# Moving two elementwise passes of a fused attention and feed-forward kernel from VectorE to ScalarE, with every engine's order of calls laid out again

### What is the reference?

```python
x = x + mlstm(layernorm(x), ctx, ctx)       # 4 heads of 128 features
x = x + ffn(layernorm(x))                   # 512 -> 2048 -> 512

# mlstm, per head: causal linear attention with gates
igate, fgate = concat([q, k, v]) @ kernels + biases
log_D = cumsum(log_sigmoid(fg))[s] - cumsum(...)[t] + ig[t]      (t <= s)
C = (q k^T / sqrt(128)) * exp(log_D - max)
h = C / max(|sum C|, exp(-max)) @ v
h = (h - mean(h)) * rsqrt(var(h) + 1e-6) * outnorm_weight        # the head norm
# ffn: activations rounded to 8 bits by their row's largest magnitude, weights to -1, 0, 1
```

### Which lines change?

1. `x_norm` moves from VectorE to ScalarE. It becomes one Identity activation with a scale per partition (`ra`) and a bias per partition (`nb`). GpSimd makes `nb = -mean * ra` in a third small instruction of `x_rstd`.
2. The mean subtraction of `x1_scale` moves to ScalarE as the new call `x1_less_mean`: `work = -1 * x + mean`, the negative of what it was. `xs` is made with -127 instead of 127 to match.
3. New waits protect the single buffers: `x1_stats` waits until the unit before has been through `x1_rstd` and `x1_less_mean`, `x1_rstd` waits for the `xs` of the unit before, and `x_stats` and `x_rstd` wait for the readers of the group before.
4. All call lists are written in another order, on all five engines, in the opening and in the iteration. `AT_ORDER` has scores of batch 2 ahead of the state product of batch 0. The opening's warming matmuls (`keep_warm`) are distributed differently, 139 instead of 135.

```diff
 AT_ORDER = [
-    ("scores0", 1), ("scores1", 1), ("num0", 0), ("state0", 0), ("scores2", 1), ("scores3", 1),
+    ("scores0", 1), ("scores1", 1), ("num0", 0), ("scores2", 1), ("state0", 0), ("scores3", 1),
...
@@ ScalarE
+            def x_norm(g, b, slot):
...
+                act.wait_ge(arstd, arstd_at)
+                if live(xn_T_at):
+                    act.wait_ge(xn_T, xn_T_at)
+                nc.scalar.activation(xn[:, b % 2:b % 2 + 1, :], xin[:, bass.ds(slot, 1), b, :], ACT.Identity,
+                                     bias=nb[:, b:b + 1], scale=ra[:, b:b + 1]).then_inc(xn_ready, 1)
+
+            def x1_less_mean(g, b, slot):
...
+                act.wait_ge(stat2, g * 4 + (b + 1))
+                nc.scalar.activation(work[:, b % 2:b % 2 + 1, :], xin[:, bass.ds(slot, 1), b, :], ACT.Identity,
+                                     bias=mv_2[:, 0:1], scale=-1.0).then_inc(x1_less, 1)
...
@@ ScalarE, iteration, around the head norm of batch 1
+                round_h(former, 2, 1)
+                x1_less_mean(now, 0, slot_now)
                 round_x(now, 0)
-                round_h(former, 2, 1)
+                silu(former, 3, 2)
+                norm_heads(now, 1)
+                silu(former, 3, 3)
                 exp_soft(coming)
-                norm_heads(now, 1)
...
@@ VectorE
-            def x_norm(g, b, slot):
...
-                V.tensor_scalar(xn[:, b % 2:b % 2 + 1, :], xin[:, bass.ds(slot, 1), b, :], mv_a[:, b, 0:1], ra[:, b:b + 1],
-                                ALU.subtract, ALU.mult).then_inc(xn_ready, 1)
...
             def x1_stats(g, b, slot):
...
+                if live(n_at):
+                    dve.wait_ge(rstd2, n_at)
+                    dve.wait_ge(x1_less, n_at)
...
-            def x1_scale(g, b, slot):
...
-                dve.wait_ge(stat2, n + 1)
-                V.tensor_scalar(work[:, b % 2:b % 2 + 1, :], xin[:, bass.ds(slot, 1), b, :], mv_2[:, 0:1], None, ALU.subtract).then_inc(dve_seq, 1)
...
+                dve.wait_ge(x1_less, n + 1)
...
@@ GpSimd, x_rstd
+                if live(xn_ready_at):
+                    pool.wait_ge(xn_ready, xn_ready_at)
...
+                G.tensor_scalar(nb[:, b:b + 1], mv_a[:, b, 0:1], ra[:, b:b + 1], -1.0, ALU.mult, ALU.mult).then_inc(arstd, 1)
...
@@ SyncE, iteration
+                store(oldest, 2)
+                load_x(coming, 2)
+                store(oldest, 3)
+                load_v(now, 3)
+                turn_h(former, 0)
                 spread_rows(now, 2)
-                turn_h(former, 0)
-                store(oldest, 2)
                 spread_rows(now, 3)
-                load_x(coming, 2)
...
```

655 lines of the change are left out of this document (341 added, 314 removed).

### What does the profiler show before the change?

How to read it: one execution, slowest core, us unless ns; L and a number is a source line. 1 busy time by engine, 2 the same in 40 slices (tenths; PEclk the granted TensorE clock), 3 DMA queues, 4 the chain that set the end, 5 groups by cost and what they waited for, 6 DMA issues and landing times.

```text
span 669.9 us, 12001 instructions
## 1 busy us (share of the span) xinstructions
PE 573.4 (86%) x3272; PEld 366.9 (55%) x3324; DVE 532.3 (79%) x1430; ACT 447.5 (67%) x693; POOL 320.2 (48%) x483
## 2 busy tenths in 40 slices
PE   8775497789889897999889898989889989879995
PEld 7775465466546654556546645656445655445441
DVE  4274666879898898898798897898898888988872
ACT  2667486665767676867668676867767786865651
POOL 4038853264653367274652476264653467145200
PEclk9997887899889898999799997999999998999998
DMA  8695203604534255422625255422644234421324
GB/s 332 247 382 205 111 1 110 174 15 92 179 101 122 47 158 151 115 63 72 182 78 141 47 158 153 113 60 71 183 102 118 63 69 136 111 48 37 91 62 110
DMA packets 100767, 80.52 MB, mean 120 GB/s; under 512 B 69248, under 2 KB 85760, under 8 KB 98176
## 3 DMA queue, kind: packets, MB, share of 16 engines
q1 hardware_dynamic: 100160, 79.71, 41.1%
q10 hardware_dynamic: 576, 0.44, 0.3%
HBM read 54.84 MB, written 8.52 MB: 95 GB/s over the span
## 4 chain that ended last, share of the span: by engine, by line
DVE 32%; PE 23%; issue 15%; ACT 14%; POOL 9%; DMA 4%; SPq 1%; DVEq 1%; ACTq 1%; POOLq 0%
PE GU L672 7%; PE AT L636 4%; DVE st_b L1361 4%; ACT work L948 4%; DVE FF L1431 3%; PE ACC L687 3%; POOL pb L1809 3%; DVE amax L1450 3%; PE AT L619 2%; ACT L925 2%; DVE q L1403 2%; DVE st L1389 2%; DVE work L1400 2%; DMA xin<-in_x 2%; PE AT L565 2%
## 5 line engine op out<-in xcount | busy, mean ns | idle before, releaser
L672 PE MATMUL GU<-WQ,xqT 128*128 128x512 bf16 x981 | 235.3, 387 | 11.4 <-DVE FF L1431 7.5
L672 PEld LDWEIGHTS GU<-WQ,xqT 128*128 128x128 bf16 x1024 | 100.8, 100 | 117.8 <-issue 11.3
L687 PE MATMUL ACC<-WQ,FF 128*128 128x512 bf16 x503 | 116.3, 382 | 12.7 <-DMA FF<-FF 12.2
L1431 DVE TENSOR_TENSOR FF<-FF,GU 128x512 f32<-128x512 f32 x128 | 86.6, 682 | 19.3 <-ACT FF L980 10.7
L980 ACT ACTIVATE FF<-GU,cgu 128x512 f32<-128x512 f32 x128 | 87.0, 687 | 17.9 <-PE GU L672 16.6
L687 PEld LDWEIGHTS ACC<-WQ,FF 128*128 128x128 bf16 x512 | 49.7, 98 | 74.2 <-issue 9.8
L988 ACT ACTIVATE FF<-FF,hs 128x1024 int16<-128x1024 f32 x64 | 72.0, 1141 | 27.2 <-DVE hs L1462 27.1
L948 ACT ACTIVATE work<-AT,pb 128x128 f32<-128x128 f32 x128 | 48.1, 457 | 45.9 <-POOL pb L1812 43.2
L1774 POOL TENSOR_TENSOR qw<-qT,bc 128x512 f32<-128x512 f32 x28 | 36.5, 1303 | 87.9 <-DMA bc<-gate_rows 85.5
L619 PE MATMUL AT<-vext,CT 128*128 128x129 f32 x256 | 54.6, 306 | 12.5 <-ACT gate_parts L886 7.5
L636 PE MATMUL AT<-vext,ku 128*128 128x129 f32 x224 | 35.7, 307 | 27.0 <-ACT work L948 27.0
(11 more groups left out here) (121 smaller groups left out, 1085.0 us busy)
## 6 DMA issues: line engine op xcount, KB each, us to landing
bc<-gate_rows SPq DMA_DIRECT2D x32, 512.0 KB, 5.0
xin<-in_x SPq DMA_DIRECT2D x32, 256.0 KB, 3.4
kT<-in_ctx_t SPq DMA_DIRECT2D x8, 1024.0 KB, 5.3
vext<-in_ctx SPq DMA_DIRECT2D x32, 256.0 KB, 4.5
out<-FF SPq DMA_DIRECT2D x32, 256.0 KB, 3.0
WQ<-in_w_gate SPq DMA_DIRECT2D x4, 1024.0 KB, 9.1
FF<-in_w_up SPq DMA_DIRECT2D x4, 1024.0 KB, 13.3
WQ<-in_w_down SPq DMA_DIRECT2D x2, 1024.0 KB, 8.1
```

Of the source, the lines that this page charges most:

```text
L672: last = nc.tensor.matmul(dst, xqT[:, b, P * k:P * (k + 1)], w[:, k, 512 * j:512 * (j + 1)], start=(k == 0), stop=(k == KC - 1))
L687: last = nc.tensor.matmul(ACC[:, :], hT[:, b % 2, P * k:P * (k + 1)], WD[:, 4 * place(2, k // 4) + k % 4, :], start=(k == 0), stop=(k == J ...
L1431: V.tensor_tensor(h[:, b % 2, 512 * j:512 * (j + 1)], sg[:, j % 2, :], GU[:, 2 * (j % 2) + 1, :], ALU.mult).then_inc(h_done, 1)
```

### What were the times without the change?

| | |
|---|---|
| median of 3 runs | 669.45 us |
| the profiled execution | 671.67 us, its span 669.9 us |
| TensorE busy | 573.4 us, 86% |
| VectorE busy | 532.3 us, 79% |
| ScalarE busy | 447.5 us, 67% |
| GpSimd busy | 320.2 us, 48% |
| mean granted TensorE clock | 0.951 |

### What was expected?

It took waits between engines along bank pair AT, with no engine full, to bound the kernel. 671.7 - 10 (loop) - 5 (opening) - 1 (ending) = 655.7 us; it predicted 655, range 636 to 682.

### Faster or slower?

The edit saved 4.1% of the run time.

The changed kernel took 640.22 us (median of 4 runs, 637.71 to 642.04), the one before, run beside it, 668.03 (666.13 to 677.91). The ratio is 0.959, with a 95% interval of 0.954 to 0.964: faster by 4.1%, where the forecast, 655 us, had 2%. The profiled execution has a span of 635.9 us and took 637.7: it is the fastest of the four, while the profiled execution before, 671.7, lies above its median. So the two profiles differ by 34.0 us and the medians by 27.8, and some 6 of the 34 are spread between executions.

A forecast was written before the change was run, and what follows sets the result against it.

The forecast's parts named there:

- Busy times: Whole run: VectorE's busy time falls by 40 to 44 us, ScalarE's rises by 38 to 46 (48 less table loads).
- GpSimd: 32 added small multiplications at 248 ns, 7.9 us, costing nothing in the loop; about 0.5 us in the opening's first unit.
- The waits: ScalarE's norm_heads waits for GpSimd under 43 us in total; TensorE's wait for norm_heads falls from 27.0 to about 15.
- the walk: One new loop iteration traced along bank pair AT: TensorE's calls 64.4 us plus holes 7.6, giving 72.0 as lower bound.
- The loop: Five iterations: period from 75.1 to 73.1 us, taken near the middle of 72.0 and 74.4; 2.0 us each, 10 in all.
- The size of `norm_heads(2)`: Third head norm in the loop, no longer behind exp_rows on ScalarE: -2.1 us per iteration.
- My paragraph on the state product of 1.94 us: Behind TensorE's 2.06 us idle time, calls run at the lower clock: about 2 us more in an iteration that has it.
- the rival of the larger win: Clock stays high and the DMA wait goes: 71 us per period, 8 us in the opening, 642 us; chance 0.22.
- The relief of VectorE: 42.1 us of passes leave VectorE, off the period as a sum; head-norm statistics find it free more often.
- The opening: Before the loop: 5 us gained, bounds +5 to -12, from later gates against spread-out clips; first gate_up at 77 to 84.
- The ending: After the loop: VectorE at 69.9 of 94.4 us, only the last group's subtractions less: -1 us.
- ScalarE as the pace-setter: Loop and opening: added passes on ScalarE delay norm_heads, period 77.1 us, opening +5, 687 us in all; chance 0.16.

The follow-up runs named there:

- e4: Changed kernel with the first norm alone back on VectorE, without GpSimd's nb row: 640.7 us, period 69.8 us.
- e8: Changed kernel with norm_heads(now,2) put back behind exp_rows(coming) on ScalarE, in loop and opening: 666.9 us, period 75.0 us.
- e7: Kernel before, in its old order, with norm_heads(now,2) moved ahead of exp_rows(coming) on ScalarE, loop and opening: 672.5 us, period 74.4 us.
- e3: Changed kernel with the subtraction of the second mean alone back on VectorE: 660.5 us, period 72.8 us.
- e1: Changed kernel's order of calls on every engine, with both passes back on VectorE: 657.1 us, period 72.4 us.
- e10: Changed kernel with state_step(now,3) put back to the end of TensorE's iteration: 646.0 us, period 70.9 us.
- e11: Changed kernel with x_stats(coming,1) moved on VectorE from behind convert_h(oldest,3) to behind x1_scale(former,3): 644.6 us, period 71.3 us.
- e14: Changed kernel with weigh_keys(now,0) and weigh_q(now,0) ahead of head_scale(former,3) on GpSimd, as in the order before: 653.5 us, period 72.5 us.

### Why was the forecast half right?

- **Busy times.** VectorE -41.2 (forecast 40 to 44). ScalarE +36.6, under 38 to 46. The durations were right (x_norm 810 ns against 813, x1_less_mean 719 against 687: 48.7 us), but a pass overlaps its successor, and busy time counts the overlap once: at 462.48 a subtraction of 0.73 us is followed by the next instruction 0.61 us later. Table loads fell only from 81 to 79 in the whole run.
- **GpSimd.** +0.8 us, not +7.9. The added row took 8.7 us (272 ns each), and about 8 came back on balance, most of it in two rows of `head_scale` (13.0 to 8.7 and 36.9 to 32.7 us) and in `ku` (32.1 to 28.8). That this is because they meet VectorE's passes less often is likely by the earlier trace rows and not shown. As I said, nearly all off the path: e4, with the first norm on VectorE and no such row, is no slower.
- **The waits.** `norm_heads` for GpSimd 22.3 (under 43, right); TensorE for `norm_heads` 10.5 (forecast 15). The new wait of `round_x` for `xs`, 34.2 us in total instead of 12.3, is for the most part the idle time that the walk found ahead of `norm_heads(1)` (2.94 us in the iteration from 403.2, where the walk had about 2), and the hole there is 0.51, as given.
- **The loop, the step that failed.** -2.0 us an iteration forecast, -4.8 measured: 8 against 19.2 us in the four iterations that can be cut at the same event. The size of two figures was wrong. First, the walk gave 72.0 and I called it a lower bound, since it "starts every call as early as its inputs allow". The iteration took 70.1. Its calls were slightly low (64.4 against 65.0), its holes high: 7.6 against 5.1. The `gate_up` behind `copy_xqT(1)` has 1.00 instead of 1.5, and it is VectorE's `multiply` that ends it; the numerators' holes, 0.8 and 1.0, were 0.34 and 0.62. Second, I added 1.1 us by going half-way to 74.4. The 66.8 in it was misread: the row is 75.50 us long, and the iteration from 425.56 ends at 499.17, so 1.8 us of the next one are counted in. Its own busy time is 64.92, which would have given 72.5. Half-way is then 72.3, and the loop's term -14 instead of -10. The same iteration, at full clock, took 73.6 us before, so my 73.1 left almost nothing for the change itself. The measured iteration has 64.5 busy and 5.1 of holes, 69.6 of 70.1.
- **The size of `norm_heads(2)`.** -2.1 us in the walk. In the new order having it early is worth 4.8 (e8): the hole that it avoids is 2.9 us, of which others take back 0.7, and the lower clock behind it adds about 2.6. It is worth that only there; alone in the old order it is worth nothing (e7), which the walk could not tell. My paragraph on the state product of 1.94 us had this price ("about 2 us more") and I left it to the rival of the larger win. That rival, 642 us with a clock that stays high and 71 us a period, is what happened. Its DMA wait was that for `load_x`: two such transfers (5.25 and 5.14 us) stood in the chain that ended last, and none does now. What that gave was not measured by itself. The DMA wait that left the iterations is another one, 1.1 to 1.2 us ahead of `down(3)`, which the forecast did not name.
- **The relief of VectorE.** I gave the 42 us no price of their own ("off the period as a sum"). For the first norm that is right (e4); for the subtraction it is wrong by 2.4 to 2.6 us a period (e3, and e1 against e4). The busy sum, 64.9 of 75, hid a stretch in which VectorE has no room: 17.2 of the last 18.2 us of the iteration before.
- **The opening.** -5 forecast, -6.7 in the profiled pair. Four executions with the very opening of the changed kernel (after, e10, e11, e14) reach the loop at 192.4, 197.5, 192.4 and 197.2 us, so its size is uncertain by some 3 us. The first `gate_up` was at 78.1, in 77 to 84.
- **The ending.** From the start of the fifth iteration on, the forecast had 2 + 1 = 3 us and the profiled pair shows 8.1. The fifth iteration itself gives 3.3 (from one last transposition of rounded input to the next, 72.6 us before and 69.2 after), so about 4.8 fall on the ending, for which I had 1. No experiment looks at it.
- **ScalarE as the pace-setter.** False. Taking 3.2 us of passes from it per period (e4) gave 0.4 us. The Trainium skill, "ScalarE: Activation LUTs", section "Rules for kernel authors", would keep both passes on VectorE, and by that rule this rival was the likely one. For the first norm the runs do not decide against it; for the subtraction they do, by 20 us, as ScalarE had more room in the full stretch (busy 14.1 of 17.3 us) than VectorE (16.3).

### What carries over to other kernels?

Price a moved pass by the stretch in which it stands and by who waits for it, not by its engine's share of the span: the first norm's four passes cost nothing on VectorE, and the subtraction's four cost 2.4 us a period. After closing a hole, look for what the same calls wait for next before you count the gain; here one of 2.06 us gave way to two of 1.14 and 0.82, and in the old order even both edits together gave nothing. Cut an iteration at the same event at both ends before you take a busy time from it; 1.8 us too many were more than a third of the gain. Where the granted clock differs between iterations, the cost of the idle time ahead of the fall belongs to the forecast and not to a rival.
